# Two of the eight low halves of Wh made by GpSimd, in steps 4 to 7 of an LSTM kernel

## Chip, cores and metric

The kernel runs on 1 core of one Trainium2 chip. The metric is the device time in microseconds (us) of one execution, as the median of a few runs.

## Reference

The reference is a residual LSTM layer. B = 32 sequences, T = 128 steps, width 512, float32:

```
xW = einsum('ntd,dg->ntg', x, Wx) + b          # [32, 128, 2048]
step: a = xW[:, t] + h @ Wh                    # Wh [512, 2048]
      i, f, o = sigmoid(three blocks of 512);  g = tanh(the fourth)
      c = f * c + i * g;   h = o * tanh(c)
out[:, t] = x[:, t] + h                        # h starts as cond_1024, c as 0
```

## The kernel before

Each step is one accumulation in a PSUM bank of 128 partitions x 512: four column groups of 32 partitions hold four blocks of 128 hidden units for the 32 sequences, and the 512 columns are the four gates. A float32 product is replaced by float16 ones: a matrix is scaled by a power of two, its high part `HI` is the float16 rounding, its low part `LO` is the scaled value minus `HI`, and the product is HI\*HI + HI\*LO + LO\*HI, which makes 48 matmuls with Wx for each step and 48 with Wh.

The weights come in as float32 and are split on the chip while the first steps already run. Wh has eight halves q = 0 to 7 of 128 x 1024: half q is row block m = q // 2. ScalarE makes the high halves (`weight_hi`, L297), two after the gate work of each of steps 3, 4, 5 and 6 (L353 to L357). VectorE makes the low halves (`weight_lo`, L423, in one scalar_tensor_tensor: raw times scale, minus HI) when their high half is there. Until they are ready, the recurrent products that lead to steps 1 to 7 run on the raw float32 weights (`first_recurrent`, L676, 32 matmuls each). The one that leads to step 8 is the first that uses the split (`first_split`, L708 to L720), issued behind step 7's gate work: HI\*HI, LO\*HI, then HI\*LO, which waits for `wh_lo_ready`. From then on all steps are the loop's.

All queues are written by hand. TensorE's is: the x product of three steps ahead, then the recurrent product that ends the next step's gates (`gates_done`). ScalarE then does if_act (L335), g_act, o_act; VectorE fc (L545), ig (L547), c (L551, two halves); ScalarE tanh (L344, two halves); VectorE the scaled h and its 32x32 transposes (L559 and L563 in the raw steps, L567 and L571 later), each half of which releases half of TensorE's next recurrent product. Behind that chain, in the same step, VectorE does h (L574), the output add `out_buf` (L589), and one list of jobs for each of the first eight steps (`first_jobs`): low halves of Wh, scales and maxima of x, low parts of x (`x_lo`, L471), the turn of a block of x (L439). After step 7's low part of h and before its out_buf comes half 7 (L584). GpSimd only takes maxima across partitions (`top_of`, L267), one for each chunk of four steps; its loop starts at L284. SyncE's queue issues the DMAs of x and of the output, released by `x_turned` and `out_ready`.

Of the kernel before, what the change touches and what calls it, by code (L numbers as in the profile page):

```python
# [7 lines left out]
ALU = mybir.AluOpType  # L8
# [5 lines left out]
M = 4  # L14
# [3 lines left out]
AHEAD = PB - 1  # L18
PIECE = 2
RAW = BODY  # L20
PARTS = 2
WARM_OPEN = 5
WARM_FIRST = 8
# [4 lines left out]
HI, LO = 0, 1  # L28
# [10 lines left out]
def lstm_kernel(nc: bass.Bass, x: bass.AP, h0: bass.AP, wx: bass.AP, wh: bass.AP, bias: bass.AP,  # L39
# [5 lines left out]
    GC = G * P  # L45
    CW = P // PARTS
    MW = M // PARTS
    NCH = T // CH
# [12 lines left out]
    with ctx:  # L61
# [3 lines left out]
        def sem(name):  # L65
            return ctx.enter_context(nc.semaphore(name))

        wx_raw = sb("wx_raw", [P, M, G * H], F32)
        wh_raw = sb("wh_raw", [P, M, G * H], F32)
        wx_part = sb("wx_part", [P, 2, M, G * H], F16)  # L70
        wh_part = sb("wh_part", [P, 2, M, G * H], F16)
# [13 lines left out]
        wh_scale = sb("wh_scale", [P, 1], I32)  # L85
# [54 lines left out]
        wx_lo_ready = sem("wx_lo_ready")  # L140
# [3 lines left out]
        wh_scale_ready = sem("wh_scale_ready")  # L144
        wh_hi_ready = sem("wh_hi_ready")
        wh_lo_ready = sem("wh_lo_ready")
        opened = sem("opened")
        ones_ready = sem("ones_ready")
        bias_spread = sem("bias_spread")
# [28 lines left out]
        f32v = lambda t: t.bitcast(F32)  # L178
        i32v = lambda t: t.bitcast(I32)
        known = lambda i: isinstance(i, int)  # L180
# [7 lines left out]
        def half(q):  # L188
            return q // 2, HALF * (q % 2), HALF * (q % 2) + HALF
# [74 lines left out]
        @block.gpsimd  # L264
        def _(pool):
            def top_of(top, part, ready):
                pool.partition_all_reduce(top, part, P, bass.bass_isa.ReduceOp.max).then_inc(ready, 1)  # L267

            def x_top_of(i, k):
                pool.wait_ge(x_max_ready, chunk_of(i, k))  # L270
                pool.sem_inc(x_max_seen, 1)
                top_of(x_top[:, k % 2:k % 2 + 1], x_max[:, k % 2:k % 2 + 1], x_top_ready)

            pool.memset(spare[:, 0:1], 0.0).then_inc(spare_ready, 1)
            pool.memset(zeros[:, :], 0.0).then_inc(zeros_ready, 1)
            pool.wait_ge(spare_ready, 1)
            top_of(spare[:, 1:2], spare[:, 0:1], spare_done)
            x_top_of(0, 1)
            pool.wait_ge(wx_max_ready, 1)
            top_of(wx_top[:, :], wx_max1[:, :], wx_top_ready)  # L280
            x_top_of(1, 0)
            pool.wait_ge(wh_max_ready, 1)
            top_of(wh_top[:, :], wh_max1[:, :], wh_top_ready)
            with pool.Fori(1, NCH // 2 - 1) as i:  # L284
                for k in (1, 2):
                    x_top_of(i, k)
            x_top_of(NCH // 2 - 1, 1)
# [111 lines left out]
        def _(dve):  # L399
# [86 lines left out]
            def wh_pieces(*halves):  # L486
                for q in halves:
                    weight_lo(wh_raw, wh_part, wh_scale, q, wh_hi_ready, wh_lo_ready)
# [18 lines left out]
            def first_jobs(s):  # L507
                if s == 0:
                    for q in (5, 6, 7):
                        weight_lo(wx_raw, wx_part, wx_scale, q, wx_hi_ready, wx_lo_ready)  # L510
                if s == 1:
                    step_scales(0, 1)
                    x_max_of(0, 2)
                    x_turn_of(0, 2)
                    weight_top(wh_raw, 3, 0, HALF, wh_max[:, 3:4])
                if s == 2:
                    wh_scale_of()
                if s == 3:
                    floor_of()
                    x_scales(0, 2)  # L520
                    wh_pieces(0)
                    x_turn_of(0, 3)
                if s == 4:
                    x_lo(0, 2, 0)
                    wh_pieces(1, 2)
                if s == 5:
                    step_scales(0, 2)
                    x_scales(0, 3)
                    wh_pieces(3, 4)
                if s == 6:  # L530
                    x_lo(0, 2, 1)
                    x_max_of(0, 4)
                    wh_pieces(5, 6)
                if s == 7:
                    x_turn_of(0, 4)

            def step(i, s):
                u, k, r = s % 2, s // CH, s % CH
                now = step_of(i, s)
                last = known(i) and now == T - 1  # L540
# [7 lines left out]
                                        op=ALU.mult).then_inc(ig_ready, 1)  # L548
                dve.wait_ge(ig_ready, now + 1)
                for f in range(PARTS):  # L550
                    nc.vector.tensor_tensor(out=of_units(c[:, u, :], f), in0=of_units(fc[:, :], f),  # L551
                                            in1=of_units(ig[:, :], f), op=ALU.add).then_inc(c_ready, 1)
                if not last and r == CH - 1:
                    dve.wait_ge(step_scales_ready, chunk_of(i, k) + 2)
                for f in range(PARTS):
                    mine = slice(CW * f, CW * f + CW)
                    dve.wait_ge(tc_ready, PARTS * now + f + 1)
                    if raw:
                        nc.vector.scalar_tensor_tensor(  # L559
                            out=h_full[:, mine], in0=tc[:, u, mine], scalar=to_h,  # L560
                            in1=o_act[:, u, mine], op0=ALU.mult, op1=ALU.mult).then_inc(h_hi_ready, 1)
# [4 lines left out]
                    elif not last:  # L566
                        nc.vector.scalar_tensor_tensor(  # L567
                            out=h_part[:, HI, mine], in0=tc[:, u, mine], scalar=to_h,
                            in1=o_act[:, u, mine], op0=ALU.mult, op1=ALU.mult).then_inc(h_hi_ready, 1)
# [5 lines left out]
                                        op=ALU.mult).then_inc(h_ready, 1)  # L575
                dve.wait_ge(h_ready, now + 1)
                if not raw and not last:
                    nc.vector.scalar_tensor_tensor(out=h_part[:, LO, :], in0=h[:, :], scalar=to_h,  # L578
                                                   in1=h_part[:, HI, :], op0=ALU.mult,
# [1 line left out]
                    dve.wait_ge(h_lo_ready, now - RAW + 2)  # L581
                    nc.vector.transpose(hT[:, 1 - u, LO, :, :].rearrange("p m b -> p (m b)"),  # L582
                                        h_part[:, LO, :]).then_inc(hT_lo_ready, 1)
                if known(i) and now == RAW - 1:  # L584
                    wh_pieces(7)
                if r == 0:
                    dve.wait_ge(x_res_loaded[k % 2], 16 * J * (i + 1))
                    dve.wait_ge(out_stored[k % 2], OUT_FREE + 16 * J * i)
# [1 line left out]
                    out=out_buf[:, k % 2, r, :].rearrange("p (x a) -> p x a", a=M),  # L590
                    in0=h[:, :].rearrange("p (a x) -> p x a", a=M),
                    in1=x_res[:, k % 2, r, :].rearrange("p (x a) -> p x a", a=M),
                    op=ALU.add).then_inc(out_ready, 1)
# [58 lines left out]
        def _(pe):  # L652
# [7 lines left out]
            def h_product(s, a, b, m, stop=False):  # L660
                for j in range(J):
                    last = nc.tensor.matmul(  # L662
                        gates[Q * j:Q * j + Q, s % PB, :], hT[:, s % 2, a, m, :],
                        unit_block(wh_part, b, m, j), start=False, stop=stop, skip_group_check=True)
                return last
# [42 lines left out]
            def first_split(s):  # L708
                for f in range(PARTS):
                    pe.wait_ge(hT_hi_ready, PARTS * s + f + 1)  # L710
                    for m in range(MW * f, MW * f + MW):
                        pe.wait_ge(wh_hi_ready, 2 * (m + 1))
                        h_product(s, HI, HI, m)
                pe.wait_ge(hT_lo_ready, 1)
                for m in range(M):
                    h_product(s, LO, HI, m)
                for m in range(M):
                    pe.wait_ge(wh_lo_ready, 2 * (m + 1))
                    last = h_product(s, HI, LO, m, stop=m == M - 1)
                last.then_inc(gates_done, 1)  # L720

            def product(i, s):
# [47 lines left out]
            for m in range(M):  # L770
                pe.wait_ge(wx_in[m], 16)
                for s in range(CH):
                    last = x_full(s, m)
# [6 lines left out]
            for e in range(2):  # L780
                pe.wait_ge(wh_last[e], 16)
                last = h_last_product(e)
# [16 lines left out]
            for s in range(T - 1 - PB * LOOPS):  # L799
                now = PB * LOOPS + s  # L800
# [31 lines left out]
```

## Time and profile before

| | us |
|---|---|
| median of 3 runs | 703.18 (702.13 to 703.23) |
| profiled execution: its own time | 701.94 |
| its span in the trace | 700.2 |
| TensorE busy | 692.3 of the span |
| VectorE busy | 504.5 |
| ScalarE busy | 325.5 |
| GpSimd busy | 13.6 |

The span is what the trace covers, first to last instruction; the execution's own time has 1.74 us around it. Times in the timeline are from the start of the span. The granted TensorE clock was 1.00 of full speed in the stretches read.

### The profile page before, as it was taken

The page shows a single profiled execution, that of the slowest core. Times are in us where ns is not written, and L with a number is a line of the kernel's source. Part 1 is how long each engine was busy: PE and PEld are TensorE (multiplying, and loading weights), DVE is VectorE, ACT ScalarE, POOL GpSimd, SP SyncE. Part 2 cuts the span into 40 slices and gives each one's busy share as a digit, 9 for nine tenths or more (in the row PEclk, how much of TensorE's full clock was granted, in tenths as well). Part 3 has the DMA queues.
Part 4 walks back from the last instruction along what each step waited for, and adds up shares of the span by engine and source line. Part 5 has one row for each costly group of instructions (what it writes and reads, how often), then busy time and mean ns, then how long its engine had stood idle before and what let it go on. Part 6 is the DMA issues. An engine that isn't in the chain of part 4 may idle for free.

```text
span 700.2 us, 30368 instructions
## 1 busy us (share of the span) xinstructions
PE 692.3 (99%) x12301; PEld 322.8 (46%) x12301; DVE 504.5 (72%) x1865; ACT 325.5 (46%) x860; POOL 13.6 (2%) x40
## 2 busy tenths in 40 slices
PE   9999999999999999999999999999999999999996
PEld 2333444444444444444444444444444444444443
DVE  3789877767777777677777777777767777777664
ACT  4867444444444443444544444444444344444442
POOL 0000000000000000000000000000000000000000
PEclk9999999999999999999999999999999999999999
DMA  9701111011111011111001111101111101111100
GB/s 328 248 21 43 48 47 24 23 44 45 45 45 33 23 34 45 45 45 40 24 26 45 45 45 45 29 23 38 45 45 45 38 22 30 45 30 30 30 15 17
DMA packets 56869, 33.91 MB, mean 48 GB/s; under 512 B 6417, under 2 KB 55697, under 8 KB 55953
## 3 DMA queue, kind: packets, MB, share of 16 engines
q1 hardware_dynamic: 56464, 33.48, 17.4%
q8 instruction: 12, 0.20, 0.1%
q10 hardware_dynamic: 386, 0.17, 0.1%
q14 instruction: 7, 0.06, 0.0%
HBM read 25.24 MB, written 8.39 MB: 48 GB/s over the span
## 4 chain that ended last, share of the span: by engine, by line
PE 92%; DVE 3%; DMA 3%; SPq 1%; ACT 1%; issue 0%; DVEq 0%
PE gates L655 45%; PE gates L662 44%; DMA wh_raw<-in_L_cond_Wh_dram 3%; PE gates L676 3%; DVE wh_part L423 1%; ACT tc L344 0%; ACT if_act L335 0%; SPq L209 0%; DVE fc L545 0%; DVE ig L547 0%; SPq L236 0%; SPq L241 0%; DVE c L551 0%; SPq L243 0%; DVE h_full L559 0%
## 5 line engine op out<-in xcount | busy, mean ns | idle before, releaser
L655 PE MATMUL gates<-wx_part,x_part 128*32 128x512 f16 x5952 | 342.7, 379 | 0.0
L662 PE MATMUL gates<-wh_part,hT 128*32 128x512 f16 x5760 | 332.0, 379 | 0.7 <-DVE hT L571 0.4
L655 PEld LDWEIGHTS gates<-wx_part,x_part 128*32 128x32 f16 x5952 | 160.0, 97 | 164.0 <-issue 4.3
L662 PEld LDWEIGHTS gates<-wh_part,hT 128*32 128x32 f16 x5760 | 145.4, 97 | 167.5 <-DVE hT L571 36.7
L335 ACT ACTIVATE if_act<-gates,unscale 128x256 f32<-128x256 f32 x128 | 60.7, 474 | 329.5 <-PE gates L662 317.8
L545 DVE TENSOR_TENSOR fc<-if_act,c 128x128 f32<-128x128 f32 x128 | 37.5, 293 | 123.3 <-ACT if_act L335 123.2
L567 DVE SCALAR_TENSOR_TENSOR h_part<-tc,h_scale,o_act 128x64 f16<-128x64 f32 x240 | 63.8, 266 | 30.9 <-ACT tc L344 30.7
L324 ACT ACTIVATE gates<-bias_units,seed_scale 128x512 f32<-128x512 f32 x124 | 83.3, 672 | 0.0
L344 ACT ACTIVATE tc<-c 128x64 f32<-128x64 f32 x256 | 59.8, 311 | 30.9 <-DVE c L551 30.9
L571 DVE STREAM_TRANSPOSE hT<-h_part 128x64 f16<-128x64 f16 x240 | 58.9, 245 | 8.3
L339 ACT ACTIVATE o_act<-gates,unscale 128x128 f32<-128x128 f32 x128 | 62.8, 491 | 0.0
L551 DVE TENSOR_TENSOR c<-fc,ig 128x64 f32<-128x64 f32 x256 | 46.4, 223 | 4.4
L337 ACT ACTIVATE g_act<-gates,unscale 128x128 f32<-128x128 f32 x128 | 46.1, 361 | 0.0
L578 DVE SCALAR_TENSOR_TENSOR h_part<-h,h_scale,h_part 128x128 f16<-128x128 f32 x120 | 42.3, 353 | 4.2
L589 DVE TENSOR_TENSOR out_buf<-h,x_res 128x128 f32<-128x128 f32 x128 | 43.6, 341 | 0.3
L582 DVE STREAM_TRANSPOSE hT<-h_part 128x128 f16<-128x128 f16 x120 | 37.5, 312 | 4.1
L547 DVE TENSOR_TENSOR ig<-if_act,g_act 128x128 f32<-128x128 f32 x128 | 37.5, 293 | 0.0
L439 DVE STREAM_TRANSPOSE x_turn<-x_raw 128x512 f32<-128x512 f32 x31 | 35.6, 1148 | 0.0
L574 DVE TENSOR_TENSOR h<-tc,o_act 128x128 f32<-128x128 f32 x128 | 32.1, 250 | 0.5 <-ACT tc L344 0.5
L312 ACT ACTIVATE x_part<-x_turn,x_scale 128x256 f16<-128x256 f32 x60 | 29.6, 494 | 0.2 <-issue 0.2
L676 PE MATMUL gates<-wh_raw,hT_full 128*32 128x512 f32 x248 | 28.2, 594 | 0.3 <-DVE hT_full L563 0.2
L471 DVE SCALAR_TENSOR_TENSOR x_part<-x_turn,x_scale,x_part 128x256 f16<-128x256 f32 x60 | 28.4, 473 | 0.0
(67 smaller groups left out, 189.9 us busy)
## 6 DMA issues: line engine op xcount, KB each, us to landing
x_res<-in_x_dram SPq DMA_DIRECT2D x128, 64.0 KB, 1.9
x_raw<-in_x_dram SPq DMA_DIRECT2D x126, 64.0 KB, 2.0
out_dram<-out_buf SPq DMA_DIRECT2D x124, 64.0 KB, 1.6
wx_raw<-in_L_cond_Wx_dram SPq DMA_DIRECT2D x4, 1024.0 KB, 8.0
wh_raw<-in_L_cond_Wh_dram SPq DMA_DIRECT2D x3, 1024.0 KB, 13.9
wh_raw<-in_L_cond_Wh_dram SPq DMA_DIRECT2D x2, 512.0 KB, 18.0
out_dram<-out_buf SPq DMA_DIRECT2D x4, 48.0 KB, 1.6
x_raw<-in_x_dram ACTq DMA_DIRECT2D x2, 64.0 KB, 1.9
```

What stands on the lines that cost most here:

```text
L324: act.activation(gates[:, s % PB, :], bias_units[:, :], ACT.Copy, scale=seed_scale[:, k % 2:k % 2 + 1]).then_inc(seeded, 1)
L335: act.activation(if_act[:, u, :, :].rearrange("p a c -> p (a c)"), bank[:, 0:2 * P], ACT.Sigmoid, scale=back).then_inc(if_ready, 1)
L337: act.activation(g_act[:, u, :], bank[:, 3 * P:4 * P], ACT.Tanh, scale=back).then_inc(g_ready, 1)
L339: act.activation(o_act[:, u, :].rearrange("p (a x) -> p x a", a=M), bank[:, 2 * P:3 * P].rearrange("p (x a) -> p x a", a=M), ACT.Sigmoid, ...
L344: act.activation(of_blocks(tc[:, u, :], f), of_units(c[:, u, :], f), ACT.Tanh)\
L551: nc.vector.tensor_tensor(out=of_units(c[:, u, :], f), in0=of_units(fc[:, :], f), in1=of_units(ig[:, :], f), op=ALU.add).then_inc(c_ready, 1)
L567: nc.vector.scalar_tensor_tensor(out=h_part[:, HI, mine], in0=tc[:, u, mine], scalar=to_h, in1=o_act[:, u, mine], op0=ALU.mult, op1=ALU.mu ...
L571: nc.vector.transpose(hT[:, 1 - u, HI, MW * f:MW * f + MW, :].rearrange("p m b -> p (m b)"), h_part[:, HI, mine]).then_inc(hT_hi_ready, 1)
L589: nc.vector.tensor_tensor(out=out_buf[:, k % 2, r, :].rearrange("p (x a) -> p x a", a=M), in0=h[:, :].rearrange("p (a x) -> p x a", a=M), ...
L655: last = nc.tensor.matmul(gates[Q * j:Q * j + Q, s % PB, :], x_part[:, a, s % CH, m, :], unit_block(wx_part, b, m, j), start=False, stop=F ...
L662: last = nc.tensor.matmul(gates[Q * j:Q * j + Q, s % PB, :], hT[:, s % 2, a, m, :], unit_block(wh_part, b, m, j), start=False, stop=stop, ...
L676: last = nc.tensor.matmul(gates[Q * j:Q * j + Q, s % PB, :], hT_full[:, s % 2, m, :], raw_block(wh_raw, m, j), start=False, stop=m == M - ...
```

## The change

Halves 4 and 5 of Wh's low part (row block m = 2) go to GpSimd. GpSimd multiplies the raw half by the scale into `wx_raw`, which is no longer needed as a weight, in float32 (a tensor_scalar), then subtracts the high half (a tensor_tensor). Ahead of these four operations it takes the maximum of chunk 3, and behind them that of chunk 4; both were the first turn of its loop, which now starts at 2. VectorE's lists: step 5 makes half 3 instead of 3 and 4, step 6 makes 6 and 7 instead of 5 and 6, and step 7 makes none. TensorE takes row block 2 last in the HI\*LO part of `first_split` and waits for it on a new semaphore.

```diff
+POOL_HALVES = (4, 5)
@@ gpsimd
-            with pool.Fori(1, NCH // 2 - 1) as i:
+            x_top_of(1, 1)
+            pool.wait_ge(wh_scale_ready, 1)
+            pool.wait_ge(wx_lo_ready, 2 * M)
+            for q in POOL_HALVES:
+                m, a, b = half(q)
+                pool.wait_ge(wh_hi_ready, q + 1)
+                pool.tensor_scalar(wx_raw[:, m, a:b], wh_raw[:, m, a:b], f32v(wh_scale[:, :]), None,
+                                   ALU.mult).then_inc(wh_scaled, 1)
+                pool.wait_ge(wh_scaled, q - POOL_HALVES[0] + 1)
+                pool.tensor_tensor(out=wh_part[:, LO, m, a:b], in0=wx_raw[:, m, a:b],
+                                   in1=wh_part[:, HI, m, a:b], op=ALU.subtract).then_inc(wh_lo_late, 1)
+            x_top_of(2, 0)
+            with pool.Fori(2, NCH // 2 - 1) as i:
@@ vector, first_jobs
                 if s == 5:
-                    wh_pieces(3, 4)
+                    wh_pieces(3)
                 if s == 6:
-                    wh_pieces(5, 6)
+                    wh_pieces(6, 7)
@@ vector, step
-                if known(i) and now == RAW - 1:
-                    wh_pieces(7)
@@ tensor, first_split
-                for m in range(M):
-                    pe.wait_ge(wh_lo_ready, 2 * (m + 1))
-                    last = h_product(s, HI, LO, m, stop=m == M - 1)
+                for m in (0, 1, 3, 2):
+                    if m == 2:
+                        pe.wait_ge(wh_lo_late, 2)
+                    else:
+                        pe.wait_ge(wh_lo_ready, 2 * min(m + 1, 3))
+                    last = h_product(s, HI, LO, m, stop=m == 2)
```

## Rows read from the trace of the kernel before

**Rows 1.** Page: span; busy us (share of the span) xinstructions of TensorE

```profile
span 700.2 us, 30368 instructions
PE 692.3 (99%) x12301; PEld 322.8 (46%) x12301; DVE 504.5 (72%) x1865; ACT 325.5 (46%) x860; POOL 13.6 (2%) x40
```

**Rows 2.** The chain that ended last, merged, stretch 45 to 90 us, by line

```profile
by line: PE gates L655 26.8%; PE gates L676 22.5%; PE gates L662 15.9%; DVE wh_part L423 10.6%; ACT tc L344 2.2%; DVE hT_full L563 2.2%; DVE h_full L559 2.1%; DVE out_buf L589 1.7%; DVE ig L547 1.7%; DVE c L551 1.6%; DVE fc L545 1.6%; issue
```

**Rows 3.** Busy time by stretch: steps 5, 6, 7, 8, from if_act to if_act

```profile
60.16:66.20 6.04, 6.04 (x88) 2.34 (x84) 5.09 (x19) 4.63 (x10) 0.00 (x0) 1.00 0.01 3
66.20:72.23 6.03, 6.03 (x88) 2.33 (x84) 5.64 (x15) 4.21 (x8) 1.20 (x1) 1.00 0.00 0
72.23:78.04 5.81, 5.52 (x104) 2.44 (x100) 5.32 (x15) 2.54 (x8) 0.00 (x0) 1.00 0.01 3
78.04:83.18 5.14, 5.14 (x104) 2.39 (x99) 3.76 (x14) 2.10 (x6) 0.00 (x0) 1.00 0.48 124
```

**Rows 4.** Timeline, steps 0 and 1: start us, us, engine line op

```profile
32.83 3.67 DVE L423 SCALAR_TENSOR_TENSOR wx_part<-wx_raw,wx_scale,wx_part 128x1024 f16<-128x1024 f32 x3
...
35.62 0.47 ACT L335 ACTIVATE if_act<-gates,unscale 128x256 f32<-128x256 f32 x1 [0.72 <-PE gates L676]
...
36.40 0.30 DVE L545 TENSOR_TENSOR fc<-if_act,c 128x128 f32<-128x128 f32 x1
...
41.88 0.47 ACT L335 ACTIVATE if_act<-gates,unscale 128x256 f32<-128x256 f32 x1 [1.75 <-PE gates L676]
```

**Rows 5.** Timeline, from step 5's high halves to step 7's fc

```profile
62.45 2.17 ACT L297 ACTIVATE wh_part<-wh_raw,wh_scale 128x1024 f16<-128x1024 f32 x2
...
64.33 2.47 DVE L423 SCALAR_TENSOR_TENSOR wh_part<-wh_raw,wh_scale,wh_part 128x1024 f16<-128x1024 f32 x2
...
66.20 0.48 ACT L335 ACTIVATE if_act<-gates,unscale 128x256 f32<-128x256 f32 x1 [1.17 <-PE gates L676]
...
66.71 0.28 DVE L545 TENSOR_TENSOR fc<-if_act,c 128x128 f32<-128x128 f32 x1
...
67.91 0.28 DVE L559 SCALAR_TENSOR_TENSOR h_full<-tc,h_scale,o_act 128x64 f32<-128x64 f32 x1 [0.25 <-ACT tc L344]
68.23 0.25 DVE L563 STREAM_TRANSPOSE hT_full<-h_full 128x64 f32<-128x64 f32 x1
...
68.53 3.63 PE L676 MATMUL gates<-wh_raw,hT_full 128*32 128x512 f32 x32
...
70.42 2.48 DVE L423 SCALAR_TENSOR_TENSOR wh_part<-wh_raw,wh_scale,wh_part 128x1024 f16<-128x1024 f32 x2
70.71 1.20 POOL L267 PARTITION_ALL_REDUCE x_top<-x_max  x1 [22.25 <-DVE x_max L430]
...
72.23 0.48 ACT L335 ACTIVATE if_act<-gates,unscale 128x256 f32<-128x256 f32 x1 [1.57 <-PE gates L676]
...
72.81 0.29 DVE L545 TENSOR_TENSOR fc<-if_act,c 128x128 f32<-128x128 f32 x1
```

**Rows 6.** Timeline, step 7's tail and step 8's fc

```profile
75.63 0.31 DVE L582 STREAM_TRANSPOSE hT<-h_part 128x128 f16<-128x128 f16 x1
75.86 1.24 DVE L423 SCALAR_TENSOR_TENSOR wh_part<-wh_raw,wh_scale,wh_part 128x1024 f16<-128x1024 f32 x1
75.99 1.91 PE L662 MATMUL gates<-wh_part,hT 128*32 128x512 f16 x32 [0.29 <-DVE hT L582]
...
78.54 0.29 DVE L545 TENSOR_TENSOR fc<-if_act,c 128x128 f32<-128x128 f32 x1
```

**Rows 7.** GpSimd's timeline: its two sizes of memset

```profile
0.73 0.10 POOL L274 MEMSET spare<- 128x1 f32 x1 [0.29 <-POOLq L819]
0.76 0.53 POOL L275 MEMSET zeros<- 128x512 f16 x1
```

**Rows 8.** Line L267: duration ns min/median/max, first and last start

```profile
L267 POOL PARTITION_ALL_REDUCE x_top<-x_max x31: 352/352/1201, 11.8 to 632.7; - x31
```

**Rows 9.** Timeline, step 9: chunk 4's maximum is used

```profile
87.49 0.20 DVE L449 TENSOR_SCALAR x_top<-x_top,x_floor 128x1 f32<-128x1 f32 x1
```

More of the change, by code:

```diff
@@ L146, in lstm_kernel @@
         wh_lo_ready = sem("wh_lo_ready")
+        wh_lo_late = sem("wh_lo_late")
+        wh_scaled = sem("wh_scaled")
         opened = sem("opened")
```

## Prediction

> **What bounds the kernel now.** I read the page first, for the engine that has no air. TensorE is busy 99% of the span, the others far less, GpSimd next to nothing [rows 1]. So a microsecond counts only if TensorE gets through its queue sooner or is made to wait. Then I read the chain of waits around the change. It puts 10.6% of the stretch from 45 to 90 us on VectorE's low halves, L423 [rows 2]. Read alone, that promises a gain; the timeline has to confirm it. A chain view follows one of two paths that end together, so I looked at how late each step really is.
>
> By stretches from one if_act to the next, steps 5 and 6 take 6.04 and 6.03 us, with TensorE busy in all of both; step 7 takes 5.81 us with TensorE busy 5.52, and step 8, already as in the loop, 5.14 [rows 3]. Two paths run inside each step: TensorE's x product, and the chain if_act, fc, ig, c, tanh, h, transpose. In step 6 the first transpose ends at 68.23 + 0.25 = 68.48 and TensorE's recurrent product starts at 68.53 with no gap behind the x product [rows 5]: the two end within 0.05 us of each other. What lateness of VectorE costs is seen at step 0 to 1: three low halves of Wx run to 36.50, fc starts 0.78 us behind if_act, and the step takes 41.88 - 35.62 = 6.26 us [rows 4]. In step 6 fc starts 66.71 - 66.20 = 0.51 us behind if_act [rows 5] and the step takes 6.03. So 0.27 us of lateness cost 0.23: about 0.04 us is free, the rest is paid almost in full.
>
> **The change, part by part.** *Half 4 leaves step 5.* VectorE loses one operation of 2.47 / 2 = 1.24 us [rows 5]. It ended its pair at 66.80, and the fc behind it started 0.51 us after if_act, which is if_act's own 0.48 and a hand-over [rows 5]. Step 6 could not have begun its fc sooner. Worth 0 to 0.02 us; VectorE instead stands idle about 1.2 us there.
>
> *Halves 6 and 7 in place of 5 and 6 in step 6.* Two operations before and after. Their high halves come from ScalarE's pair in step 6; from the pattern of its pair in step 5 (2.17 us for two, starting 62.45 - 60.16 = 2.29 us into the step [rows 3, 5]) they are there at about 69.6 and 70.7, ahead of 70.42 and 71.6, where VectorE wants them. Step 7's fc, 0.58 us behind if_act [rows 5], stays 0.07 us late. 0 us.
>
> *Half 7 leaves step 7.* It runs 75.86 to 77.10. TensorE's 32 matmuls from 75.99 run through in 1.91 us; its one gap, 0.29 us, is ahead of them, for the low part of h, before half 7 starts [rows 6]. So the half isn't waited for. The output add and the turn of x come 1.2 us sooner; the next fc, at 78.54 against if_act at 78.04, is already at its 0.50 [rows 3, 6]. SyncE's queue has the same DMAs, its transfers of x and out are released at most 1.2 us sooner, and they are not waited for. 0 us.
>
> *Order 0, 1, 3, 2.* The same 16 matmuls; block 2 begins behind 28 of the 32 matmuls. In step 8, 96 of them take 5.14 us [rows 3], 0.0535 us each, so that is 75.99 + 28 x 0.0535 = 77.5 [rows 6]. That is GpSimd's deadline. The wait on TensorE stands at the very end of step 8's gates; behind it in the queue lies everything.
>
> *GpSimd's four operations.* Half 4's high part is ready about 62.45 + 1.1 = 63.55 and half 5's at 64.62 [rows 5], so GpSimd starts at about 63.65. The trace has no such GpSimd operation. The nearest rows are its memsets: 0.10 us for one element in a partition and 0.53 us for 512, so 0.84 ns for each further element, and one pass over 1024 is 0.96 us [rows 7]. For the tensor_scalar I take this pass, 1.0 us; at the dear end two passes, 1.8. For the tensor_tensor, with two inputs and an output, the cheap end is one pass, 0.96, the dear end three, 2.7; I take the middle, 1.8 us. Alone, GpSimd would need 1.0 + 1.8 + 1.0 + 1.8 and four hand-overs of 0.1, so it would be done at 69.7, nearly 8 us ahead of 77.5; at the dear ends, 63.65 + 9.4 = 73.1, still in time. Chunk 3's maximum was taken at 48 us in the same order as before; chunk 4's comes behind the four operations, but is wanted only at 87.49 [rows 9]. Both cost 0.
>
> The Trainium skill, "GPSIMD Engine Reference", section 3.1, gives 4497 ns for a GpSimd tensor_tensor of 2048 float32 elements. Halved, an estimate from that page is 2.25 us for each subtraction, and the sum below would come out about 0.9 us higher with it.
>
> *What GpSimd does to VectorE.* This is the term that decides. Of 31 GpSimd maxima over x, the median takes 352 ns and one 1201 ns [rows 8]. The long one started at 70.71, inside VectorE's low half 5, which began at 70.42 and, at half of 2.48 a piece plus its drain, ended about 71.70; the maximum ended at 71.91, about 0.2 us behind that end [rows 5]. It reads one element in a partition, so a mere sharing of bandwidth would not hold it for 0.85 us. A VectorE operation with two SBUF inputs kept it out until it ended, and then it got in, although another low half was waiting in VectorE's queue. The trace has no row for the other direction, a long GpSimd operation that keeps VectorE out. The bounds are nothing, and its full length each time. I take the full length, because the row it is nearest to shows whole-instruction turns.
>
> The Trainium skill, "SBUF — State Buffer", section "Who interferes with whom", says just this of both directions: a VectorE instruction with two SBUF inputs and a GpSimd instruction that reads SBUF exclude each other for the whole instruction, whichever comes first. The long maximum agrees for one direction. By this rule the time is that of the sum below; if it fails, it is that of no change.
>
> Now the sum. fc, ig, c, the scaled h, x_lo, out_buf and L423 all have two SBUF inputs. The first tensor_scalar, 63.65 to 64.65, holds up half 3 (due 64.33) to 64.65; it ends about 65.93, into room that half 4 has left: 0 us. The first tensor_tensor then runs 65.93 to 67.73 and fc, due 66.71, is 1.0 us late. The second tensor_scalar and tensor_tensor take their turns among step 6's operations: 1.0 and 1.8 us. VectorE has almost no room there: 0.25 us ahead of the scaled h [rows 5], and 5.64 us busy of 6.03 [rows 3]. Whatever of it falls behind the transposes makes step 7's fc late by as much, as that has no slack either. Sum: 1.0 + 1.0 + 1.8 - 0.25 = +3.55 us. On the profiled execution: span 700.2 to 703.75, own time 701.94 to 705.5. The median stands 1.24 us above the profiled one: 703.18 + 3.5 = **706.7 us**.
>
> With both operations at the cheap ends the first tensor_tensor ends at 66.9, 0.2 late, and the sum is 0.2 + 0.96 + 0.96, less up to 0.85 of idle and single-input work: +1.3. At the dear ends: half 3 ends at 66.73, the first tensor_tensor at 69.4, 2.7 late, then 1.8 and 2.7: +7.2.
>
> **The rivals.** *A: VectorE is not held up.* GpSimd works beside it, or is the one that waits. For it: only GpSimd is seen waiting [rows 5]; half 6 behind the maximum was not visibly late, though that held the port for a moment only. Then everything removed was hidden, everything added is hidden: 703.2, from 702.4 to 704.0. *B: VectorE always wins, and GpSimd comes too late for TensorE.* GpSimd then gets only what VectorE leaves free of two-input work: about 0.7 us before half 3, 1.1 behind it, 0.25 + 0.3 + 0.6 in step 6, 2.2 in step 7, in all 5.2 us up to 77.5 against 5.6 needed: +0.4 us, and +1.5 with a dearer tensor_tensor, at the dear end more. It decides from 5.2 us of need on. Against it: the long maximum got its turn between two of VectorE's pieces. 704.7. *C, the other side: the chain view is right.* Half 4 is on the path into step 6 and 7 ahead of step 8; each gives back up to 1.24 us: 703.2 - 2.5 = 700.7. It decides from the point where VectorE's pair ends later than 0.04 us behind if_act's end; the rows put it at 66.80 with fc starting at 66.71, so it doesn't reach that point.
>
> **How the numbers follow.** My forecast, whole-instruction turns: 0.55, its own range 704.5 to 710.4. A: 0.33. B: 0.06, slower in most of it. C: 0.06. A change of 0.2%, 1.4 us, is about what a measurement of this kernel can tell from none. Slower: 0.55 + 0.06 = 0.61; same 0.33; faster 0.06. As cases of both kinds hold much of the chance, the range reaches from A's lower part, 702.6, to 709.6, which leaves out C, a little of A, and the dearest prices.
>
> **What would show it.** Steps: fc at step 6 later than 0.6 us behind if_act, and gaps in VectorE's row where GpSimd's operations lie; the stretches of steps 5, 6 and 7 longer than 6.04, 6.03 and 5.81, in sum by 3.5 us, and all later steps as before; no wait of TensorE for GpSimd in first_split. Forecast wrong: fc 0.5 us behind if_act with GpSimd's work beside it (A), or a wait of TensorE for `wh_lo_late` (B), or step 5 to 7 shorter (C).

## The result and the profile after

| | before | after |
|---|---|---|
| median, us | 702.65 (4 runs) | 706.75 (4 runs, 706.70 to 707.86) |
| ratio | 1 | 1.0063, 95% interval 1.0051 to 1.0076 |
| span of the profiled execution, us | 700.2 | 705.0 |

The kernel became slower by 0.6%, within the range given and very near the number. Whether it got there by the way the prediction describes is another matter, and the trace says: only in part.

The same stretches as [rows 3], if_act to if_act, steps 5 to 8, in the kernel after. The columns are TensorE, its weight loads, VectorE, ScalarE and GpSimd, busy us and instructions, then the granted TensorE clock; four shorter stretches inside step 6 follow:

```profile
60.44:66.48 6.04, 6.04 (x88) 2.34 (x84) 4.90 (x18) 4.62 (x9) 2.38 (x1) 1.00 0.01 3
66.48:76.89 10.41, 7.93 (x88) 2.69 (x84) 9.52 (x14) 4.21 (x8) 7.77 (x4) 0.84 0.00 0
76.89:82.82 5.93, 5.63 (x104) 2.45 (x100) 4.63 (x14) 2.55 (x8) 0.38 (x1) 1.00 0.07 17
82.82:87.97 5.15, 5.15 (x104) 2.39 (x99) 3.36 (x13) 2.10 (x7) 0.00 (x0) 1.00 0.50 127
...
69.00:71.40 2.40, 0.00 (x1) 0.00 (x0) 2.09 (x6) 0.88 (x3) 2.40 (x2) 1.00 0.00 0
71.40:72.40 1.00, 0.92 (x8) 0.38 (x12) 0.93 (x6) 1.00 (x2) 0.92 (x2) 0.73 0.00 0
72.40:73.40 1.00, 1.00 (x8) 0.22 (x4) 1.00 (x2) 1.00 (x2) 1.00 (x1) 0.50 0.00 0
...
75.40:76.90 1.50, 1.50 (x24) 0.49 (x20) 1.50 (x2) 0.01 (x1) 0.00 (x0) 1.00 0.00 0
```

Against 6.04, 6.03, 5.81 and 5.14 before, step 6 is longer by 4.38 us, step 7 by 0.12, the others by 0.01 at most: 4.51 us. The remaining 0.28 of the span's 4.8 had come in before step 5 (its if_act stands at 60.44, not 60.16). And the clock column shows what the prediction had not thought of: in step 6, behind TensorE's idle stretch, the granted clock falls to 0.50, its lower level of 1.2 GHz.

Timeline of the kernel after: VectorE, from half 3 to step 7's fc. Compare each duration with its usual one: half 3 1.28 us, ig 0.29, the two c together 0.36, x_lo 0.48.

```profile
64.60 1.68 DVE L438 SCALAR_TENSOR_TENSOR wh_part<-wh_raw,wh_scale,wh_part 128x1024 f16<-128x1024 f32 x1
66.99 0.29 DVE L560 TENSOR_TENSOR fc<-if_act,c 128x128 f32<-128x128 f32 x1 [0.70 <-ACT if_act L350]
67.25 2.18 DVE L562 TENSOR_TENSOR ig<-if_act,g_act 128x128 f32<-128x128 f32 x1
69.46 1.16 DVE L566 TENSOR_TENSOR c<-fc,ig 128x64 f32<-128x64 f32 x2
70.86 0.28 DVE L574 SCALAR_TENSOR_TENSOR h_full<-tc,h_scale,o_act 128x64 f32<-128x64 f32 x1 [0.24 <-ACT tc L359]
...
72.38 2.31 DVE L486 SCALAR_TENSOR_TENSOR x_part<-x_turn,x_scale,x_part 128x256 f16<-128x256 f32 x1
...
77.60 0.28 DVE L560 TENSOR_TENSOR fc<-if_act,c 128x128 f32<-128x128 f32 x1
```

GpSimd in the same kernel: its four operations, and the maximum behind them:

```profile
64.10 2.86 POOL L293 TENSOR_SCALAR wx_raw<-wh_raw,wh_scale 128x1024 f32<-128x1024 f32 x1 [15.30 <-ACT wh_part L312]
67.04 2.24 POOL L296 TENSOR_TENSOR wh_part<-wx_raw,wh_part 128x1024 f16<-128x1024 f32 x1
69.27 2.87 POOL L293 TENSOR_SCALAR wx_raw<-wh_raw,wh_scale 128x1024 f32<-128x1024 f32 x1
72.22 2.19 POOL L296 TENSOR_TENSOR wh_part<-wx_raw,wh_part 128x1024 f16<-128x1024 f32 x1
81.34 0.38 POOL L270 PARTITION_ALL_REDUCE x_top<-x_max  x1 [6.92 <-issue]
```

A held operation shows as a long one, with no gap in VectorE's row: ig's bar begins at 67.25, right behind fc, and lasts 2.18 us. So ig is 1.89 us too long, under the first subtraction; the two c 0.80, under the second scaling; x_lo 1.83, under the second subtraction; half 3 0.40, under the first scaling, in the room that half 4 had left. What VectorE loses is the part of the hold that is left when it asks: half 3 came free 0.90 us behind the scaling's start (64.60 + 0.40 against 64.10), c 0.99 us, ig 2.10 us and x_lo 1.99 us behind the start of a subtraction. TensorE saw this, in the same kernel:

```profile
66.23 2.77 PE L668 MATMUL gates<-wx_part,x_part 128*32 128x512 f16 x48
71.48 5.34 PE L689 MATMUL gates<-wh_raw,hT_full 128*32 128x512 f32 x32 [2.48 <-DVE hT_full L578]
```

The recurrent product starts 71.48 - 66.48 = 5.00 us behind if_act where it was 2.33 [rows 5]: +2.67, which is ig's 1.89 and c's 0.80, less 0.02. Then its 32 matmuls take 5.34 us where they took 3.63 [rows 5], at the low clock: +1.71. Together they are the 4.38 us.

### The profile page after: what moved, and what is told of

Its sections match the earlier page's. It is cut to its first block, busy times and chain, and to the rows that moved or that the text cites. A ratio compares the mean times of both kernels' runs of the same rounds, so it can differ in the third digit from the quotient of the medians.

```text
span 705.0 us, 30371 instructions
## 1 busy us (share of the span) xinstructions
PE 694.1 (98%) x12301; PEld 323.8 (46%) x12301; DVE 505.8 (72%) x1863; ACT 325.5 (46%) x860; POOL 22.8 (3%) x44
## 4 chain that ended last, share of the span: by engine, by line
PE 92%; DMA 3%; DVE 3%; SPq 1%; ACT 1%; issue 0%; DVEq 0%
PE gates L668 45%; PE gates L675 44%; PE gates L689 3%; DMA wh_raw<-in_L_cond_Wh_dram 3%; DVE ig L562 0%; SPq L212 0%; ACT if_act L350 0%; DVE wh_part L438 0%; DVE c L566 0%; DVE x_part L486 0%; ACT tc L359 0%; SPq L239 0%; SPq L244 0%; DVE fc L560 0%; SPq L246 0%
## 5 line engine op out<-in xcount | busy, mean ns | idle before, releaser
L562 DVE TENSOR_TENSOR ig<-if_act,g_act 128x128 f32<-128x128 f32 x128 | 39.3, 307 | 0.0
L689 PE MATMUL gates<-wh_raw,hT_full 128*32 128x512 f32 x248 | 29.9, 625 | 2.7 <-DVE hT_full L578 2.7
L486 DVE SCALAR_TENSOR_TENSOR x_part<-x_turn,x_scale,x_part 128x256 f16<-128x256 f32 x60 | 30.3, 505 | 0.0
L270 POOL PARTITION_ALL_REDUCE x_top<-x_max x31 | 10.9, 351 | 585.2 <-DVE x_max L445 578.3
```

Source lines behind the costliest of these rows:

```text
L689: last = nc.tensor.matmul(gates[Q * j:Q * j + Q, s % PB, :], hT_full[:, s % 2, m, :], raw_block(wh_raw, m, j), start=False, stop=m == M - ...
```

## The experiments

Twelve kernels were run. Ratios are to the kernel before, with 95% intervals. The theory after the result: GpSimd's reads hold off VectorE's two-input operations, a held chain leaves TensorE idle, and its clock falls behind an idle stretch such as that of 2.48 us. The rivals: the changed lists or the new wait cost the time; the clock fell by itself or through GpSimd; the holds simply add up.

**1. The removal alone.** GpSimd's four operations are taken out of the changed kernel, VectorE's lists stay short.

```diff
-            for q in POOL_HALVES: ...        # the four operations
-                        pe.wait_ge(wh_lo_late, 2)
```

> The changed kernel without GpSimd's four operations: halves 4 and 5 of the low part are left out (nobody makes them), VectorE has the changed lists. Shows what taking them off VectorE is worth by itself. If what was removed was hidden (the prediction's step), the step stretches stay 6.04, 6.03 and 5.81 us and the time is 703.2 +- 0.7. If the chain view was right (rival C), 1.2 to 2.5 us less, about 701.

702.26 against 702.40, ratio 0.9999 (0.9991 to 1.0008). The stretches in it, steps 5 to 7:

```profile
60.43:66.45 6.02, 6.02 (x88) 2.35 (x84) 4.50 (x18) 4.62 (x9) 0.00 (x0) 1.00 0.01 3
66.45:72.49 6.04, 6.04 (x88) 2.37 (x84) 5.14 (x14) 4.22 (x9) 1.20 (x1) 1.00 0.00 0
72.49:78.29 5.80, 5.51 (x104) 2.45 (x100) 4.50 (x14) 2.53 (x7) 0.00 (x0) 1.00 0.09 23
```

VectorE is busy 4.50, 5.14 and 4.50 us where it was 5.09, 5.64 and 5.32 [rows 3]; the stretches are the same within 0.02. Even a free removal would have gained nothing. Rival C of the prediction is gone, and so is a cost of the changed lists and of the order 0, 1, 3, 2.

**2. The addition alone.** The kernel before, with GpSimd's four operations beside it, which write to tiles nobody reads.

```diff
+            for q in POOL_HALVES: ...        # as in the change
+                pool.tensor_tensor(out=idle_part[:, :], in0=wx_raw[:, m, a:b],
+                                   in1=wh_part[:, HI, m, a:b], op=ALU.subtract)
```

> The kernel before, all eight halves still on VectorE, with GpSimd's four operations added, which write to tiles nobody reads. If the cost is GpSimd keeping VectorE out of its second input, it is there again: about +4 to +6 us (707 to 709), more than the changed kernel since VectorE has no room. If the cost lay in the changed lists or in the wait of first_split, it is gone: 703.

707.20, ratio 1.0066 (1.0048 to 1.0084). Step 6, and TensorE's recurrent product in it:

```profile
67.18:77.99 10.81, 7.93 (x88) 2.64 (x84) 10.43 (x15) 4.21 (x8) 8.06 (x4) 0.84 0.00 0
...
72.58 5.33 PE L693 MATMUL gates<-wh_raw,hT_full 128*32 128x512 f32 x32 [2.88 <-DVE hT_full L580]
```

TensorE stood idle 2.88 us in step 6, its product took 5.33 us, and the stretch was 10.81 us. The addition alone costs as much as the whole change, without the changed lists and without the new wait.

**3. GpSimd writes only.** Memsets in place of the four operations, about as long.

```diff
-                pool.tensor_scalar(wx_raw[:, m, a:b], wh_raw[:, m, a:b], ...)
-                pool.tensor_tensor(out=wh_part[:, LO, m, a:b], in0=wx_raw[:, m, a:b], ...)
+                pool.memset(wx_raw[:, m, 0:1536], 0.0)      # three times
+                pool.memset(wh_part[:, LO, m, a:b], 0.0)
```

> The changed kernel with memsets in place of GpSimd's four operations, eight of them, some 10 us of GpSimd as before, writing but reading nothing (halves 4 and 5 of the low part are then wrong: zeros). If only GpSimd's reads keep VectorE out, ig, c and x_lo run their usual 0.29, 0.36 (two) and 0.48 us and the time is 703. If any GpSimd work does, or its writes, about 707.

702.73, ratio 0.9999 (0.9989 to 1.0010). GpSimd and VectorE in this kernel:

```profile
63.69 4.25 POOL L296 MEMSET wx_raw<- 128x1536 f32 x3 [15.22 <-ACT wh_part L315]
68.00 0.95 POOL L298 MEMSET wh_part<- 128x1024 f16 x1
69.10 4.25 POOL L296 MEMSET wx_raw<- 128x1536 f32 x3 [0.15 <-POOL wh_part L298]
```

```profile
66.92 0.29 DVE L565 TENSOR_TENSOR ig<-if_act,g_act 128x128 f32<-128x128 f32 x1
67.25 0.37 DVE L569 TENSOR_TENSOR c<-fc,ig 128x64 f32<-128x64 f32 x2
```

With 10.4 us of GpSimd's writes beside them, ig and c take what they always take. x_lo takes 0.47 us. It is the reading that holds VectorE off, not GpSimd's work as such. The Trainium skill, "SBUF — State Buffer", section "Who interferes with whom", says that a VectorE instruction with two SBUF inputs contends with a GpSimd instruction that reads SBUF, and not with one that only writes it. Runs 2 and 3 agree.

**4. TensorE kept busy.** The changed kernel, with spare matmuls in the idle stretch.

```diff
+                if s == RAW - 2:
+                    warm_in(10)                 # 40 matmuls, ahead of step 6's recurrent product
```

> The changed kernel with 40 spare matmuls (about 2.1 us) for TensorE between the x product and the recurrent product of step 6, where it stood idle for 2.48 us and its granted clock then fell from 1.00 to 0.50. If the idle stretch brought the clock down, it stays at 1.00, the recurrent product takes 3.6 us and not 5.3, and the time falls by up to 1.7 us, to about 705.0, unless x_lo's 1.8 us, until now covered by the slow product, comes to the surface (then 706.8). If the clock fell for another reason, nothing changes: 706.8.

706.92, ratio 1.0070 (1.0054 to 1.0086): not faster. The stretches say why, steps 6 and 7:

```profile
66.42:75.14 8.72, 8.39 (x128) 3.52 (x124) 7.82 (x12) 4.22 (x8) 7.78 (x4) 1.00 0.00 0
75.14:82.77 7.63, 5.63 (x104) 2.45 (x100) 6.35 (x16) 2.54 (x8) 0.38 (x1) 1.00 0.08 20
```

The clock stayed at 1.00, the product took 3.64 us, and step 6 fell by 1.69 us. But step 7 rose by 1.70: its fc now started 2.42 us behind if_act (77.56 against 75.14), since VectorE was still late from x_lo's hold. The expectation's second case came true: time 706.8, as x_lo's hold comes to the surface. In the changed kernel the slow clock and x_lo's hold lie over each other.

**5. The lateness without GpSimd.** Two one-input maxima on VectorE between fc and ig of step 6, in the kernel before.

```diff
+                if known(i) and now == RAW - 2:
+                    for n, width in ((0, G * H), (1, G * H // 4)):
+                        link(nc.vector.tensor_reduce(wh_max[:, 3:4], wh_raw[:, n, 0:width], AX, ALU.max,
+                                                     apply_absolute_value=True))
```

> The kernel before, GpSimd untouched, with two VectorE maxima over Wh (2048 and 512 columns, one input each, about 2.9 us) between fc and ig of step 6. It makes the chain as late as the changed kernel did without any GpSimd work. If lateness turns into idle time of TensorE and that into a low clock, the cost is 2.9 + 1.7 = about 4.6 us plus what VectorE's jobs behind do (they are in the same step, longer by the same): 707.5 to 708. If the clock fell because of GpSimd, the cost is 2.9 us: 706.

706.62, ratio 1.0057 (1.0039 to 1.0076). The maxima took 3.00 us. TensorE's product in it, and step 6:

```profile
71.24 5.34 PE L680 MATMUL gates<-wh_raw,hT_full 128*32 128x512 f32 x32 [2.78 <-DVE hT_full L567]
```

```profile
65.94:76.64 10.70, 7.92 (x88) 2.68 (x84) 9.22 (x17) 4.21 (x8) 1.20 (x1) 0.84 0.00 0
```

GpSimd did nothing unusual here and the clock fell all the same, with the same 5.34 us. Step 6 is 4.67 us longer, 3.0 of lateness and 1.7 of clock. By the trace this is the first theory's cost. The two times expected, 707.5 to 708 and 706, were counted from a kernel before of about 703, which here took 702.28, and the median of 706.62 lies between them; as a loss, its 4.3 us are nearer to the 4.6 of the theory than to the 2.9 of the rival. The low clock comes behind the idle stretch, without any GpSimd read.

**6 and 7. One kind of operation each.** In the one, only the two scalings; in the other only the two subtractions.

```diff
# 6                                            # 7
-                pool.tensor_tensor(...)       -                pool.tensor_scalar(...)
```

> The changed kernel with GpSimd's two tensor_scalars alone; the subtractions are left out, so halves 4 and 5 of the low part aren't made. One was 2.87 us long in the trace but seemed to hold VectorE up for only 0.8 us of it. If it holds the shared input only while it reads, VectorE loses at most 0.9 us for each, one of them in the room of step 5: 703.2 to 704.3. If it holds for its whole length: 2.9 to 5 us more, 706 to 708.

> The changed kernel with GpSimd's two tensor_tensors alone, on unscaled values, so halves 4 and 5 of the low part are wrong. Each seemed to hold VectorE up for 1.85 us. Started at about 63.9 and 66.1, the first meets half 3 in step 5 (hidden in part), the second fc or ig of step 6: 1.5 to 2 us of lateness, so 704.7 to 705.5, and up to 1.7 more if TensorE's clock falls. If GpSimd's reads didn't count: 703.

Scalings alone: 702.68, ratio 1.0008 (0.9999 to 1.0018), no change that can be told from none. Subtractions alone: 704.08, ratio 1.0023 (1.0013 to 1.0032). Both lie 0.5 to 0.6 us under the ranges expected, which were counted from about 703, where the kernel before took 702.28 here. VectorE, GpSimd and the stretch of step 6 in run 6:

```profile
66.86 1.08 DVE L559 TENSOR_TENSOR ig<-if_act,g_act 128x128 f32<-128x128 f32 x1
```

```profile
63.71 5.81 POOL L293 TENSOR_SCALAR wx_raw<-wh_raw,wh_scale 128x1024 f32<-128x1024 f32 x2 [15.28 <-ACT wh_part L309]
```

```profile
66.09:72.91 6.82, 6.24 (x88) 2.35 (x84) 5.93 (x14) 4.22 (x9) 3.43 (x2) 1.00 0.00 0
```

and in run 7 GpSimd's two subtractions, two of VectorE's operations under the first, fc, then TensorE and the stretch of step 6:

```profile
63.82 5.21 POOL L293 TENSOR_TENSOR wh_part<-wx_raw,wh_part 128x1024 f16<-128x1024 f32 x2 [15.29 <-ACT wh_part L309]
...
64.05 0.15 DVE L423 TENSOR_SCALAR x_scale<-x_exp 128x1 int32<-128x1 int32 x1
...
64.37 2.67 DVE L435 SCALAR_TENSOR_TENSOR wh_part<-wh_raw,wh_scale,wh_part 128x1024 f16<-128x1024 f32 x1
```

```profile
66.96 2.22 DVE L557 TENSOR_TENSOR fc<-if_act,c 128x128 f32<-128x128 f32 x1
```

```profile
70.64 3.64 PE L686 MATMUL gates<-wh_raw,hT_full 128*32 128x512 f32 x32 [1.88 <-DVE hT_full L575]
...
66.24:74.35 8.11, 6.23 (x88) 2.34 (x84) 7.73 (x15) 4.21 (x8) 2.79 (x1) 1.00 0.00 0
```

A scaling is 2.9 us long, yet ig was 0.79 us too long and step 6 took 6.82 us, +0.79. A subtraction is 2.2 us in the changed kernel and holds for nearly its whole length: fc 1.93 us too long, step 6 8.11 us, +2.08. It holds two-input operations only: under the first one half 3 took 2.67 us instead of 1.28, while x_scale, with one tensor input, took its usual 0.15 us. In run 7 TensorE was idle for 1.88 us and its product still took 3.64 us, with the granted clock at 1.00. So the scalings are cheap for VectorE and the subtractions are not; and their costs of 0.79 and 2.08 us, 2.87 together, do not explain 4.38 without the clock.

**8. The scalings early.** Both run as soon as Wh's scale is known.

```diff
             for q in POOL_HALVES:
                 m, a, b = half(q)
-                pool.wait_ge(wh_hi_ready, q + 1)
                 pool.tensor_scalar(...)
+            for q in POOL_HALVES:
+                m, a, b = half(q)
+                pool.wait_ge(wh_hi_ready, q + 1)
                 pool.wait_ge(wh_scaled, q - POOL_HALVES[0] + 1)
                 pool.tensor_tensor(...)
```

> The whole changed work, but both tensor_scalars run ahead, as soon as Wh's scale is known (48 us), not behind the high halves. By the theory of held reads each costs up to 0.9 us where it meets the chain of steps 3 to 5, TensorE has no slack there, but the idle time is too short to bring its clock down, and the subtractions cost what they did in the run with them alone: 705 to 706.5. If the order doesn't matter: 706.8.

705.12, ratio 1.0047 (1.0032 to 1.0061). Steps 4, 5 and 6:

```profile
55.22:62.26 7.04, 6.24 (x88) 2.35 (x84) 6.65 (x14) 4.23 (x9) 5.23 (x2) 1.00 0.29 77
62.26:68.64 6.38, 6.22 (x88) 2.33 (x84) 5.89 (x18) 4.62 (x9) 2.99 (x3) 1.00 0.01 3
68.64:76.65 8.01, 6.24 (x88) 2.35 (x84) 7.63 (x15) 4.21 (x9) 2.69 (x1) 1.00 0.00 0
```

The same work in three idle stretches of 0.80, 0.16 and 1.77 us and none of 2.48, and the clock stays at 1.00 in steps 4 to 6. The loss is 2.8 us by the medians and was 4.1 in the changed kernel; the intervals of the two ratios overlap, so this rests on the stretches: steps 4 to 7 lose 3.2 us here and 4.5 in the changed kernel. The scalings did not start at 48 us, as expected, but at 57.03, 7.5 us behind a reconfiguration of GpSimd at 49.5 (see the last section), and so met steps 4 and 5.

The same trace has a low clock where GpSimd does nothing, ahead of step 0, while TensorE waits for a DMA of Wh:

```profile
29.06 0.64 PE L698 MATMUL gates<-wh_raw,hT_full 128*32 128x256 f32 x8 [1.59 <-DMA wh_raw<-in_L_cond_Wh_dram]
...
30.00:33.00 3.00, 3.00 (x36) 1.35 (x32) 2.35 (x11) 2.76 (x7) 0.00 (x0) 0.50 0.13 36
```

Behind an idle stretch of 1.59 us the clock fell to 0.50. In runs 1 and 4 TensorE was idle at the same place for 1.82 and 1.84 us, and it stayed at 1.00. So the length of the last idle stretch does not decide by itself whether the clock falls.

**9 and 10. Do the two covers hide each other?** Both leave out the second subtraction, the one that held x_lo; the second of them also has the 40 spare matmuls.

```diff
+                if q == POOL_HALVES[0]:
                     pool.tensor_tensor(...)
# 10 also
+                if s == RAW - 2:
+                    warm_in(10)
```

> The changed kernel without GpSimd's second subtraction, the one that held x_lo for 1.83 us in step 6 (half 5 of the low part is then not made). Theory: x_lo's hold was covered in the changed kernel by the recurrent product that ran at half clock, so taking it away gains almost nothing: 706.7, with step 6 at 10.4 us and step 7 at 5.8. Rival: the holds simply add up, then 705.

> The same without the second subtraction and with the 40 spare matmuls that kept TensorE's clock at 1.00. Theory: each of the two alone gave nothing, as each covers the other; together they give 1.7 us: step 6 at 8.7 us and step 7 at 5.8, time about 705.1. Rival: if something else sets the length of the pair of steps, 706.8 as with each alone.

Run 9: 706.23, ratio 1.0061 (1.0044 to 1.0079). Run 10: 704.85, ratio 1.0046 (1.0033 to 1.0059). Steps 6 and 7, run 9 and then run 10:

```profile
66.04:76.43 10.39, 7.92 (x88) 2.55 (x84) 8.47 (x14) 4.20 (x8) 5.57 (x3) 0.84 0.00 0
76.43:82.23 5.80, 5.51 (x104) 2.35 (x100) 3.99 (x13) 2.54 (x8) 0.38 (x1) 1.00 0.11 26
```

```profile
65.88:74.59 8.71, 8.38 (x128) 3.51 (x124) 7.82 (x14) 4.23 (x8) 5.57 (x3) 1.00 0.01 2
74.59:80.39 5.80, 5.51 (x104) 2.44 (x100) 4.51 (x14) 2.55 (x7) 0.38 (x1) 1.00 0.10 23
```

| steps 6 + 7, us | clock falls | clock kept |
|---|---|---|
| with the second subtraction | 10.41 + 5.93 = 16.34 (changed kernel) | 8.72 + 7.63 = 16.35 (run 4) |
| without it | 10.39 + 5.80 = 16.19 (run 9) | 8.71 + 5.80 = 14.51 (run 10) |

Each alone gives 0.15 us at most, both together 1.83. The medians of run 9 and of the changed kernel, each against its own before, differ too little to show the 0.15; run 10's is lower, as expected, though its interval still overlaps theirs, so the gain of both together rests on the stretches. Two of run 9's six executions, of 704.32 and 704.77 us, had a mean granted clock of 1.00 over the whole kernel, where the profiled one, of 706.17 us, had 0.996. They are shorter by 1.4 to 1.9 us, about what the low clock of step 6 costs: the same program doesn't get the low clock there each time.

**11. Another order in first_split.** The kernel before, with the low part of h used later.

```diff
-                pe.wait_ge(hT_lo_ready, 1)
-                for m in range(M):
-                    h_product(s, LO, HI, m)
-                for m in range(M):
+                for m in range(M - 1):
                     pe.wait_ge(wh_lo_ready, 2 * (m + 1))
-                    last = h_product(s, HI, LO, m, stop=m == M - 1)
+                    h_product(s, HI, LO, m)
+                pe.wait_ge(hT_lo_ready, 1)
+                for m in range(M):
+                    h_product(s, LO, HI, m)
+                pe.wait_ge(wh_lo_ready, 2 * M)
+                last = h_product(s, HI, LO, M - 1, stop=True)
```

> The kernel before, all low halves on VectorE, with another order in first_split: HI*HI, then HI*LO of row blocks 0 to 2, whose halves are there already, then LO*HI, and HI*LO of block 3 last. TensorE's gap of about 0.5 us ahead of LO*HI in step 7, where it waited for the low part of h, should close: step 7 from 5.81 to 5.3 us, time 0.5 us less, which is under what a measurement tells from no change. If the gap only moves, 5.8 us.

701.52 against 701.98, ratio 0.9995 (0.9986 to 1.0004). Step 7 in it:

```profile
72.19:77.63 5.44, 5.44 (x104) 2.45 (x100) 4.95 (x15) 2.55 (x7) 0.00 (x0) 1.00 0.02 3
```

5.44 us where it was 5.81 and 5.3 was expected, TensorE busy in all of it. The gap of [rows 6], 0.29 us and not the 0.5 of the expectation, is closed, and 0.06 us comes back in step 8, whose stretch is 5.20. It is the fastest trace of all, by 0.4 us of span against [rows 1], but a measurement can't tell it from no change.

**12. Quarters.** Each GpSimd operation in four pieces of 256 columns.

```diff
+                for n in range(4):
+                    e = a + HALF // 4 * n
+                    g = e + HALF // 4
+                    pool.tensor_scalar(wx_raw[:, m, e:g], wh_raw[:, m, e:g], ...)
# the subtraction in the same way
```

> The changed kernel with each GpSimd operation in four pieces of 256 columns. If holds last for one instruction, each is a quarter (about 0.2 us for a scaling, 0.5 us for a subtraction), VectorE's operations take turns with them, and more of the held time falls where VectorE doesn't need its second input; TensorE's single idle stretch may be too short to bring the clock down. 704.5 to 706. If what counts is the sum of the holds: 706.8 or more, as each piece has its own start-up.

704.97, ratio 1.0043 (1.0030 to 1.0056). Steps 6 and 7, and TensorE's two waits in step 7:

```profile
66.82:72.87 6.05, 6.05 (x88) 2.35 (x84) 5.36 (x13) 4.40 (x9) 6.05 (x9) 1.00 0.00 0
72.87:80.61 7.74, 5.80 (x104) 2.38 (x100) 6.54 (x15) 2.53 (x8) 7.13 (x7) 1.00 0.08 19
...
76.70 1.25 PE L681 MATMUL gates<-wh_part,hT 128*32 128x512 f16 x16 [1.31 <-DVE hT L592]
...
78.56 1.91 PE L681 MATMUL gates<-wh_part,hT 128*32 128x512 f16 x32 [0.61 <-DVE hT L603]
```

GpSimd's four groups of pieces took 4.42, 2.67, 5.89 and 2.66 us, in all 15.6 where the whole operations took 10.2, but each hold was short: x_lo 0.88 us instead of 0.48, step 7's fc 0.48 instead of 0.29. Step 6 lost only 0.02 us, as its chain was hardly held; VectorE's jobs behind it ran late, and fc of step 7 started 1.82 us behind if_act (74.69 against 72.87). The loss of the pair of steps is 1.95 us, the clock stays up. Smaller turns give back part of it, not all, since the short holds still add up. In step 6 five of VectorE's operations were each held for 0.20 to 0.40 us, 1.43 in all, and fc of step 7 came 1.24 us later than before. In step 7 fc, the second half of the scaled h and the low part of h were held for 0.19, 0.19 and 0.32 us more. With the 1.24 that makes about the 1.93 us that step 7 is longer.

## Why the prediction was right or wrong

*TensorE is the bound, and a late chain is paid almost in full.* Right. The 2.69 us by which ig and c were held became 2.67 us of a later start of TensorE.

*Everything removed was hidden.* Right: with the removals alone steps 5, 6 and 7 differ from before by -0.02, +0.01 and -0.01 us (run 1). The chain of waits had named the low halves with 10.6% [rows 2]; they were on a chain that ended together with another.

*Whole-instruction turns between GpSimd and VectorE.* The direction that the trace before did not show, VectorE waiting for GpSimd, is there (after, runs 2, 6 and 7), and is bound to GpSimd's reads (run 3). But the turn is not a whole instruction for every operation: the scaling is 2.87 us long and lets VectorE in 0.9 to 1.0 us behind its start, which cost VectorE 0.4 to 0.8. The rule that the prediction weighed, from the Trainium skill's page "SBUF — State Buffer", section "Who interferes with whom", gives its whole length; for the subtraction that is nearly so, for the scaling the measurement decides against it.

*GpSimd's prices.* The scaling was put at 1.0 us, at most 1.8; it took 2.87, outside the range, because it was costed as one pass like a memset. That its hold of about 1.0 us matches the price is luck: the price was meant for the whole operation. The subtraction was put at 1.8; it took 2.2 and cost VectorE 1.83 to 1.93. The estimate of 2.25 us from the Trainium skill's "GPSIMD Engine Reference", section 3.1, was the better one.

*Where the holds fall.* Put at 1.0 us ahead of fc, then 1.0 and 1.8. As the first scaling was longer, the first subtraction came in behind fc and not ahead of it: fc started 0.51 us behind if_act, on time, and ig waited 1.89. The prediction had named fc more than 0.6 us late as its own sign, and fc at 0.5 beside GpSimd's work as the sign of rival A. Read alone, the sign would have picked the wrong case; nor are there gaps in VectorE's row, where the prediction looked for them, but long bars. Then c 0.80, and x_lo 1.83.

*The step that failed: TensorE's clock is not in the sum, and with it fell "Whatever of it falls behind the transposes makes step 7's fc late by as much".* The prediction has no word on how fast TensorE goes on behind a stall. Idle for 2.48 us, it went on at half its clock, 1.71 us for one product (runs 4 and 5). In that time x_lo's hold ran off, so its 1.83 us cost 0.12. With the clock kept up (run 4) the sentence holds: step 7 then takes 7.63 us, 1.82 more than before. Term by term, measured less predicted: first subtraction +0.89 (1.89, not 1.0), second scaling -0.20 (0.80, not 1.0), second subtraction -1.68 (0.12, not 1.8), the idle time taken off +0.25 (none of it was found), the clock +1.71 (not in the sum), -0.02 for what TensorE had free: together +0.95, from 3.55 to 4.50.

*Luck in the number.* The missing clock and the overpriced x_lo nearly cancel, as the one lies over the other; the prediction didn't see either. And by the medians, 702.65 to 706.75, the loss is 4.1 us, where 3.5 were added to a before of 703.18. A loss 0.6 too small on a start 0.5 too high gives 706.7.

*Rival A* (VectorE not held) fell with the long ig, c and x_lo. *Rival B*: GpSimd was done at 74.41 and TensorE did not wait for it, though GpSimd needed 10.2 us, twice what B said it could get. (B's 5.6 us of need also left out the four hand-overs that the prediction counts elsewhere.) *Rival C* fell with run 1.

*Chunk 4's maximum, at 0.* Right in time, though it was later than thought, at 81.34. It is used at 91.95.

## What to carry to other kernels

Before moving work to an engine with time to spare, ask whether its present engine is late for anything: here VectorE's fc started 0.51 us behind if_act with the work and without. Then count what the move holds up, not how long it runs, and where each hold falls; and if a hold stops TensorE for microseconds, count a slower clock behind it as possible. When a fix for a shown cost gains nothing, look for a second limit that lies under the first, and try both fixes at once (runs 4, 9 and 10).

## What the runs showed of the hardware

- The granted clock of TensorE fell to 0.50 behind idle stretches of 2.48, 2.78 and 2.88 us (after, runs 5 and 2), and the 32 float32 matmuls then took 5.3 us instead of 3.6. Behind 1.88, 1.77 and 0.80 us (runs 7 and 8) it stayed at 1.00. There is no sharp limit between the two groups: it fell behind 1.59 us in run 8, ahead of step 0, and two executions of run 9 kept it up in spite of the stretch that TensorE is idle there, 2.48 us in the profiled one. What decides is not shown.
- GpSimd's tensor_scalar over 128 x 1024 float32 took 2.87 us, longer than its tensor_tensor with 2.2, but kept VectorE's two-input operations off for only its first 0.9 to 1.0 us. Operations with one tensor input were not held (run 7). Two in a row spanned 5.81 us (run 6), so the length is real and no artefact of one record. The Trainium skill, "Perfetto Trace Analysis", section "GPSIMD Engine Instruction", advises to go by the spacing and not the reported span; here the two agree.
- After GpSimd's elementwise operations the next maximum across partitions started late. The profile has a reconfiguration (MODIFY_POOL_CONFIG) at 48.7 us ahead of the first scaling and another at 75.7, and the maximum came at 81.34, 5.6 us behind the second. In run 3, with memsets alone, there was none of it and the maximum came at 74.66, 0.30 us behind the last memset. The Trainium skill, "GPSIMD Engine Reference", section 2.1, gives about 6 us for the first call after such a load; that agrees. Nobody waited for it here. The way in takes time as well: in run 8 the reconfiguration came at 49.5 and the first scaling, which waited for nothing else, at 57.03.
